# A vision tower on one core: the order of ScalarE's work in the mixing stage, and the engine that makes the block keys of the convolution attention

## The chip, the cores and the metric

The kernel runs on one core of one Trainium2 chip, as one launch. The metric is the device time in microseconds. A core has TensorE (PE in the profile: matrix products and transposes into PSUM), VectorE (DVE), ScalarE (ACT), GpSimd (POOL) and SyncE (SP, which issues the DMAs). Each engine runs its own list of instructions in order, and the lists meet in semaphores only: an instruction that waits holds up all that is queued behind it on its engine.

## The reference, cut to what matters

Sixteen images of 49 tokens with 256 features pass through a tokenizer and four blocks of an attention part and a feed-forward part, each behind a layer normalisation. The change touches two of these parts. The attention of block 2 convolves its scores over the heads and over neighbouring keys before the softmax:

```python
Q = (query @ Wq.T + bq).reshape(b, s, h, dh).transpose(0, 2, 1, 3)
K = (query @ Wk.T + bk).reshape(b, s, h, dh).transpose(0, 2, 1, 3)
scores = jnp.einsum('bhqd,bhkd->bhqk', Q, K) / np.sqrt(dh).astype(np.float32)
x = scores.transpose(0, 2, 1, 3).reshape(b * s, h, s)
x = lax.conv_general_dilated(x, conv_w, window_strides=(1,), padding=[(KS // 2, KS // 2)], ...)
x = x + conv_b[None, :, None]
weights = jax.nn.softmax(scores, axis=-1)
```

The feed-forward part of block 3 mixes each token with the one before it (called "mixing" here):

```python
xr = mu_r * x + (1.0 - mu_r) * x_prev
xk = mu_k * x + (1.0 - mu_k) * x_prev
r = jax.nn.sigmoid(jnp.einsum('btc,dc->btd', xr, W_r))
k = jnp.einsum('btc,dc->btd', xk, W_k)
k_act = jnp.square(jax.nn.relu(k))
out = r * jnp.einsum('btc,dc->btd', k_act, W_v)
```

## The kernel before, in words

Everything is float32 in the two stages. Two images make a tile: an image fills 49 of the 64 slots of half a tile, so a tile has 128 rows, 98 of them valid. There are eight tiles, worked on in four steps (`STEPS`) of two tiles, called lanes (`LANES`, index `l`); lane 0 uses the first four PSUM banks, lane 1 the last four.

**Rounds.** Each stage gives each of PE, ACT and DVE a generator `steps(nxt, cur)`: the first half of the work for step `nxt` beside the second half for step `cur`. `rounds` (L146) runs steps(0, None), steps(1, 0), steps(2, 1), steps(3, 2) and steps(None, 3). The order of the lines in a generator is the order of the engine's queue. A `yield` only says how the last round of one stage is interleaved with the first round of the next. GpSimd has a plain loop over the steps.

**The convolution attention** (`conv_stage`, L1571). For step `nxt`: PE projects keys and queries of both lanes (L1617), DVE adds the key bias into a zero-padded tile `kpad` (L1726) and bias and scale into `qT` (L1731). Then come the *block keys*: one tensor-by-tensor product of `kpad` with a mask of heads, 128 x 896 elements, spreads the keys of eight heads into block-diagonal weights (L1685, helper `block_keys`). There are two of them per lane, c = 0 ("kbd_lo") on DVE and c = 1 ("kbd_hi") on GpSimd, so four per step and sixteen in the stage. PE needs both of a lane for the raw scores (L1645); ACT copies these out (L1677); PE mixes heads and neighbours with a banded matrix (L1602). In the same rounds the softmax of step `cur` goes on: DVE adds the bias (L1713), takes the maximum (L454) and subtracts it (L455), ACT takes the exponential (L460), PE turns the weights (L472) and weighs the values (L487), DVE normalises (`normalise`, L496 to L502), PE turns the result (L508), projects it (L520), DVE adds it to the tokens (L529, L531).

In DVE's queue the order is: softmax of `cur`, L1726 and L1731 of `nxt`, block keys c = 0 of both lanes of `nxt`, `normalise` of `cur`, normalised tokens of the step after (L395), the additions of `cur`. In PE's queue the turn of `cur` (L508) stands in front of the raw scores of `nxt` (L1645). GpSimd's queue has only the small powers of the layer normalisation (L386, L389) and the block keys c = 1, which wait for `kpad`.

**Mixing** (`mix_stage`, L2199). PE's queue in a round: the key product of `cur` for both lanes (L2244), the gate products of `cur` per lane (L2252, lane by lane behind DVE's product L2315 of the step before), the turn of the normalised tokens of `nxt` (L427), the value products of `cur` (L2263). ACT copies the turned tokens of `nxt` into `shifted` (L2273, one per lane), rectifies the keys of `cur` (L2278), squares them (L2281), and takes the sigmoid of the gates (L2286). DVE makes the mixed inputs of `nxt` from `shifted` (L2304, L2306, L2308: three instructions for the keys and three for the gates, for each lane, twelve in all), the normalised tokens of the step after (L395), and then multiplies gate and value of `cur` (L2315) and adds (L2318). SyncE stores the finished tokens.

Of the kernel before, what the change touches and what calls it, by code (L numbers as in the profile page):

```python
# [19 lines left out]
SLOT = 64  # L20
PAIR = 2
TILES = IMAGES // PAIR
LANES = 2
STEPS = TILES // LANES
VALID = PAIR * TOK
D = 256
# [53 lines left out]
def after(i):  # L80

    return i + 1
# [6 lines left out]
def spread(ap, axis, n):  # L89

    out = ap.unsqueeze(axis)
    shape = list(out.shape)
    shape[axis] = n
    return out.broadcast_to(shape)
# [40 lines left out]
def lanes(i):  # L135

    return range(LANES) if i is not None else ()
# [19 lines left out]
def build(nc, a, out):  # L157
    with ExitStack() as ctx:
# [3 lines left out]
        def sem(name):  # L162
            return ctx.enter_context(nc.semaphore(name))
# [3 lines left out]
        def bank(lane, k):  # L167
            return ps[:, 4 * lane + k, :]
# [118 lines left out]
        def need(eng, group):  # L287

            eng.wait_ge(loaded[group], 16 * len(loads[group]))
# [36 lines left out]
        shifted = cut.take([P, LANES, DC * PAIR, SLOT + 1])  # L326
# [41 lines left out]
        def all_read(dve, room, steps=STEPS):  # L368

            dve.wait_ge(room["room"], room.base + LANES * steps + LANES)  # L370
# [91 lines left out]
        def clear_probs(dve, probs):  # L462

            chain = Chain(dve, early)
            chain.link(nc.vector.memset(probs, 0.0))
# [1105 lines left out]
        def conv_stage():  # L1571
# [5 lines left out]
            s = Shared(norm_sems, NORMS.index("conv"))  # L1577
            t = Shared(attention_sems, ATTENTIONS.index("conv"))
            room = Shared(room_sems, ROOMS.index("conv"))
            e = {k: sem("conv_" + k) for k in ("clear", "band", "qT", "kpad",  # L1580
                                               "raw_psum", "raw")}


            def kbd(lane, c):


                n = PAIR * HPC * KPAD
                return v["kbd"][:, lane, c * n:(c + 1) * n].rearrange("p (b k h) -> p b k h", b=PAIR, h=HPC)
# [93 lines left out]

            def block_keys(eng, i, l, c, name):
                eng.wait_ge(e["kpad"], after(i))
                (nc.vector if name == "kbd_lo" else nc.gpsimd).tensor_tensor(  # L1685
                    kbd(l, c), spread(kpad[:, l, c], 3, HPC), spread(spread(head_mask[:], 1, KPAD), 1, PAIR),
                    ALU.mult).then_inc(t[name], 1)

            def vector(dve, before):
                need(dve, "conv")  # L1690
                clear_probs(dve, probs)


                chain = Chain(dve, early)
                for s3 in range(3):
                    n = chain.add(nc.vector.tensor_tensor(mix[:, s3], spread(taps[:, :, s3], 2, KOUT),
                                                          spread(shifts[:, s3], 1, HEADS), ALU.mult))
                chain.wait(n)
                chain.link(nc.vector.tensor_tensor(mix[:, 0], mix[:, 0], mix[:, 1], ALU.add))
                nc.vector.tensor_tensor(mix[:, 0], mix[:, 0], mix[:, 2], ALU.add).then_inc(e["band"], 1)  # L1700
                first, second = Chain(dve, early), Chain(dve, late_part)

                def steps(nxt, cur):
                    if nxt is None:
                        all_read(dve, room, steps=STEPS - 1)
                    norm_start(dve, s, first, nxt)
                    yield
                    for l in lanes(cur):
                        dve.wait_ge(t["scores"], t.done(cur, l))

                        w = HEADS * KOUT
                        for k0, nb, bk in ((0, BLOCKS_A, 0), (BLOCKS_A, BLOCKS - BLOCKS_A, 1)):
                            n = second.add(nc.vector.tensor_tensor(  # L1713
                                scores[:, l, :, k0 * KOUT:(k0 + nb) * KOUT].rearrange("p o (j k) -> p j o k", k=KOUT),
                                bank(l, 2 + bk)[:, 0:nb * w].rearrange("p (j o k) -> p j o k", o=HEADS, k=KOUT),
                                spread(spread(cbias[:], 2, KOUT), 1, nb), ALU.add))
                        second.wait(n)
                        softmax_shift(dve, t, second, scores[:, l, :, 0:TOK], probs[:, l, :, 0:TOK], cur, l)
                    yield
                    if nxt is not None:  # L1720
                        dve.wait_ge(t["qk_psum"], t.done(nxt, 0))
                        dve.wait_ge(e["clear"], 2)
                        k, q = (bank(z, 1)[:, 0:2 * LANES * VALID].rearrange("p (m l b k) -> p m l b k", m=DC, l=LANES, b=PAIR)
                                for z in range(2))
                        for c in range(DC):
                            last = nc.vector.tensor_scalar(kpad[:, :, c, :, 1:TOK + 1], k[:, c], cbk[:, c:c + 1],  # L1726
                                                           None, ALU.add)
                        last.then_inc(e["kpad"], 1)
                        dve.wait_ge(t["qk_psum"], t.done(nxt, 1))
                        for c in range(DC):  # L1730
                            last = nc.vector.tensor_scalar(images(v["qT"][:, :, c]), q[:, c], cbq[:, c:c + 1],  # L1731
                                                           float(HD) ** -0.5, ALU.add, ALU.mult)
                        last.then_inc(e["qT"], 1)
                    for l in lanes(nxt):
                        block_keys(dve, nxt, l, 0, "kbd_lo")
                    yield
                    for l in lanes(cur):
                        normalise(dve, t, second, cbv, cur, l)

                    yield  # L1740
                    yield
                    norm_finish(dve, s, nxt)
                    for l in lanes(cur):
                        residual(dve, t, room, second, cbo, cur, l)
                    if nxt is None:
                        all_read(dve, room)

                return rounds(dve, steps, before)

            def gpsimd(pool):  # L1750
                need(pool, "conv")


                pool.wait_ge(norm_sems["stats"], NORMS.index("conv") * TILES)
                nc.gpsimd.memset(kpad, 0.0).then_inc(e["clear"], 1)
                nc.gpsimd.memset(raw, 0.0).then_inc(e["clear"], 1)
                for i in range(STEPS):
                    norm_powers(pool, s, i)
                    for l in range(LANES):
                        block_keys(pool, i, l, 1, "kbd_hi")  # L1760
            return dict(tensor=tensor, scalar=scalar, vector=vector, gpsimd=gpsimd)


# [435 lines left out]
        def mix_stage():  # L2199
# [11 lines left out]
            s = Shared(norm_sems, NORMS.index("mix"))  # L2211
            room = Shared(room_sems, ROOMS.index("mix"))
            e = {k: sem("mix_" + k) for k in ("shifted", "r", "k", "r_psum", "k_psum", "opened", "kact",
                                              "v_psum", "positive", "h")}
# [53 lines left out]

            def scalar(act, before):
                def steps(nxt, cur):  # L2270
                    for l in lanes(nxt):
                        act.wait_ge(s["xT_psum"], s.done(nxt, l))
                        nc.scalar.copy(shifted[:, l, :, 1:], bank(l, 0)[:, 0:D].rearrange("p (q t) -> p q t", t=SLOT)  # L2273
                                       ).then_inc(e["shifted"], 1)
                    yield
                    if cur is not None:
                        act.wait_ge(e["k_psum"], after(cur))
                        nc.scalar.activation(positive, bank(0, 1)[:, 0:DC * LANES * VALID].rearrange("p (c t) -> p c t", c=DC),  # L2278
                                             ACT.Relu).then_inc(e["positive"], 1)
                        act.wait_ge(e["positive"], after(cur))  # L2280
                        nc.scalar.activation(kact2.rearrange("p c l (b s) -> p c (l b) s", b=PAIR)[:, :, :, 0:TOK],  # L2281
                                             positive.rearrange("p c (q s) -> p c q s", s=TOK), ACT.Square
                                             ).then_inc(e["kact"], 1)
                    for l in lanes(cur):
                        act.wait_ge(e["r_psum"], done(cur, l))
                        nc.scalar.activation(opened[:, l], bank(l, 2)[:, 0:D], ACT.Sigmoid).then_inc(e["opened"], 1)  # L2286

                return rounds(act, steps, before)
# [195 lines left out]
```

## Time and profile before

| what | value |
|---|---|
| median of 3 runs | 738.46 us (736.65 to 741.26) |
| the profiled execution's own time | 736.78 us |
| its span in the trace | 735.0 us |
| mean granted clock of TensorE in it | 0.911 of full |
| PE busy | 609.5 us (83%) |
| DVE busy | 427.3 us (58%) |
| ACT busy | 225.4 us (31%) |
| POOL busy | 168.8 us (23%) |
| chain that ended last | PE 51%, DVE 28%, POOL 7%, issue 6%, ACT 5%, DMA 1% |

The span is the time from the first to the last instruction in the trace; the time adds what lies around it, 1.8 us here. Busy shares are means over nine stages. The chain that ended last is followed back from the last instruction: at each step to what released it, or to the instruction ahead of it on its engine. The convolution stage lies at about 421 to 520 us of the span, the mixing stage at about 685 to 733 us.

### The profile page before, as it was taken

What the parts mean: (1) busy time and instruction counts of PE and PEld (TensorE: products, weight loads), DVE (VectorE), ACT (ScalarE), POOL (GpSimd) and SP (SyncE); (2) the same over time, 40 slices, a digit from 0 to 9 for tenths busy, and PEclk for the clock granted to TensorE, in tenths of its full rate; (3) what the DMA queues carried; (4) which work ended last, traced back from release to release, by engine and by line L of the source; (5) the groups of instructions that cost most, each with busy time, mean ns of one, the idle gap of its engine ahead of it and who ended that gap; (6) DMA issues with size and microseconds to landing.
All of it is one profiled execution on the core that took longest, in us unless ns stands there. A gap on an engine that the chain in (4) does not pass through costs nothing.

```text
span 735.0 us, 11236 instructions
## 1 busy us (share of the span) xinstructions
PE 609.5 (83%) x4335; PEld 444.8 (61%) x4335; DVE 427.3 (58%) x978; ACT 225.4 (31%) x492; POOL 168.8 (23%) x243
## 2 busy tenths in 40 slices
PE   7999788899999984768758898898679986989576
PEld 4688565456666663445547777687446773656465
DVE  0377644111212135779975566955667587888866
ACT  1143322122222203335532224432322252544232
POOL 3010125300000044655422042301112003222210
PEclk9999868999999995789989999998959898999789
DMA  9991041411111129410000000000000000000001
GB/s 292 307 418 55 1 172 66 136 29 44 43 44 44 44 71 296 135 30 0 2 0 1 1 3 2 2 2 2 1 0 1 0 1 0 1 1 2 0 12 33
DMA packets 29764, 42.15 MB, mean 57 GB/s; under 512 B 6913, under 2 KB 24209, under 8 KB 28562
## 3 DMA queue, kind: packets, MB, share of 16 engines
q1 hardware_dynamic: 28178, 37.26, 15.0%
q0 software_dynamic: 1536, 4.20, 1.8%
q8 instruction: 35, 0.57, 0.3%
q14 instruction: 15, 0.12, 0.1%
HBM read 33.30 MB, written 8.14 MB: 56 GB/s over the span
## 4 chain that ended last, share of the span: by engine, by line
PE 51%; DVE 28%; POOL 7%; issue 6%; ACT 5%; DMA 1%; SPq 0%; DVEq 0%; ACTq 0%; POOLq 0%
PE ps L1024 9%; PE ps L1045 5%; PE ps L1645 3%; PE ps L586 2%; DVE arena L1685 2%; PE ps L749 2%; PE ps L1818 2%; DVE smax L454 2%; POOL x_slots L1200 2%; PE ps L487 2%; DVE arena L455 2%; PE ps L2085 2%; PE ps L1837 2%; DVE stat L376 2%; PE ps L990 2%
## 5 line engine op out<-in xcount | busy, mean ns | idle before, releaser
L386 POOL TENSOR_TENSOR rstd<-meanvar,eps 128x1 f32<-128x1 f32 x64 | 12.2, 190 | 282.2 <-DVE meanvar L381 282.2
L1024 PE MATMUL ps<-experts,xT 128*128 x160 | 72.2, 594 | 2.4 <-ACT xT L1086 2.4
L1175 DVE TENSOR_TENSOR on<-on,ps 128x512 f32<-128x512 f32 x20 | 13.8, 688 | 76.3 <-ACT on L1092 76.3
L432 ACT COPY xT<-ps 128x256 f32<-128x256 f32 x48 | 16.1, 375 | 114.0 <-PE ps L427 114.0
L1024 PEld LDWEIGHTS ps<-experts,xT 128*128 128x128 f32 x160 | 30.2, 190 | 32.6 <-issue 31.7
L427 PE MATMUL ps<-w_ident,xn 128*128 128x128 f32 x112 | 21.9, 314 | 31.2 <-DVE xn L395 31.1
L1210 POOL DMA_INDIRECT experts<-y_slots,slot_out x16 | 15.5, 970 | 132.1 <-DMA y_slots<-y 127.8
L427 PEld LDWEIGHTS ps<-w_ident,xn 128*128 128x128 f32 x112 | 13.6, 154 | 43.1 <-issue 32.3
L1045 PE MATMUL ps<-experts,oT 128*128 x160 | 38.1, 381 | 1.0 <-DVE y L1182 1.0
L1092 ACT ACTIVATE on<-ps 128x512 f32<-128x512 f32 x20 | 11.9, 597 | 87.7 <-PE ps L1024 87.7
L472 PE MATMUL ps<-w_ident,arena 128*128 128x128 f32 x192 | 27.5, 297 | 11.8 <-ACT arena L460 11.8
L389 POOL TENSOR_TENSOR rstd<-rstd,half_power 128x1 f32<-128x1 f32 x64 | 36.0, 563 | 5.0
L472 PEld LDWEIGHTS ps<-w_ident,arena 128*128 128x128 f32 x192 | 23.8, 153 | 16.5 <-ACT arena L460 13.0
L1818 PE MATMUL ps<-experts,arena 128*128 128x256 f32 x128 | 30.6, 400 | 2.8 <-DVE arena L1921 2.8
L395 DVE TENSOR_SCALAR xn<-h,meanvar,rstd 128x256 f32<-128x256 f32 x56 | 24.7, 472 | 13.8 <-POOL rstd L389 13.6
L1045 PEld LDWEIGHTS ps<-experts,oT 128*128 128x128 f32 x160 | 28.9, 191 | 4.7 <-issue 1.6
L1818 PEld LDWEIGHTS ps<-experts,arena 128*128 128x128 f32 x128 | 25.8, 202 | 8.9 <-issue 5.0
L449 ACT COPY vbd<-ps 49x128 f32<-49x128 f32 x96 | 25.4, 264 | 10.4 <-PE ps L438 8.6
L460 ACT ACTIVATE arena<-arena 128x784 f32<-128x784 f32 x24 | 20.7, 871 | 25.2 <-DVE arena L455 25.1
L487 PE MATMUL ps<-vbd,arena 128*64 128x34 f32 x768 | 27.4, 232 | 1.1 <-ACT arena L478 0.7
L2140 POOL TENSOR_TENSOR arena<-arena,w_head_mask 128x784 f32<-128x784 f32 x8 | 18.0, 2273 | 44.4 <-ACT arena L2131 44.4
L487 PEld LDWEIGHTS ps<-vbd,arena 128*64 128x64 f32 x768 | 25.6, 145 | 4.4 <-ACT arena L478 3.9
(274 smaller groups left out, 1381.6 us busy)
## 6 DMA issues: line engine op xcount, KB each, us to landing
experts<-in_moe_up SPq DMA_DIRECT2D x8, 1024.0 KB, 14.5
experts<-in_moe_down SPq DMA_DIRECT2D x8, 512.0 KB, 15.6
x_slots<-padded SPq DMA_DIRECT2D x1, 2560.0 KB, 10.0
arena<-x_slots SPq DMA_DIRECT2D x20, 128.0 KB, 2.2
y_slots<-y SPq DMA_DIRECT2D x20, 128.0 KB, 1.7
experts<-in_q_w SPq DMA_DIRECT2D x2, 1024.0 KB, 6.1
arena<-in_patches SPq DMA_DIRECT2D x3, 512.0 KB, 6.4
arena<-in_patches SPq DMA_DIRECT2D x1, 1536.0 KB, 10.0
```

Of the source, the lines that this page charges most:

```text
L389: nc.gpsimd.tensor_tensor(rstd[:, lane, 1:2], rstd[:, lane, 0:1], half_power[:, 0:1], ALU.pow).then_inc(s["rstd"], 1)
L395: nc.vector.tensor_scalar(xn[:, lane] if into is None else into[:, tile_of(i, lane)], h[:, tile_of(i, lane)], meanvar[:, lane, 0:1], rstd[ ...
L427: mm = pe.transpose(bank(lane, 0)[:, c * P:(c + 1) * P], x[:, c * P:(c + 1) * P], ident[:])
L449: last = nc.scalar.copy(vbd[SLOT * j:SLOT * j + TOK, lane, b, :, j, 0:HD], v[:, :, j])
L460: nc.scalar.activation(probs, probs, ACT.Exp, scale=scale).then_inc(s["probs"], 1)
L472: mm = pe.transpose(bank(lane, 2 + q // 4)[:, (q % 4) * P:(q % 4 + 1) * P], flat[:, q * P:(q + 1) * P], ident[:])
L487: mm = pe.matmul(bank(lane, 2)[SLOT * b:SLOT * (b + 1), q * 2 * VW:(q + 1) * 2 * VW], pT[:, lane, q, SLOT * b:SLOT * (b + 1)], vbd[:, lane ...
L1024: mm = pe.matmul(ps[half_of(g), 4 + 2 * (i % 2) + side, 0:FF], xgT[:, i % 2, c, half_of(g)], by_expert[:, owners[i * SIDES + g], at:at + F ...
L1045: mm = pe.matmul(ps[half_of(g), 1, 0:D], madeT[:, i % 2, f, half_of(g)], by_expert[:, owners[i * SIDES + g], at:at + D], start=(f == 0), s ...
L1645: mm = pe.matmul(bank(l, b)[c * SLOT:(c + 1) * SLOT, j * TOK:(j + 1) * TOK], lhs, v["qT"][:, l, c, SLOT * b:SLOT * b + TOK], start=True, s ...
L1818: mm = pe.matmul(bank(l, 1)[:, 0:D], wT[:, l, k], mvv[:, k], start=(k == 0), stop=(k == SC - 1))
L2140: (nc.vector if name == "kbd_lo" else nc.gpsimd).tensor_tensor(kbd(l, c), spread(images(v["kT"][:, l, c]), 2, HPC), spread(spread(head_mas ...
```

## The change

In the convolution stage DVE makes all four block keys of a step, lane by lane (c = 0 and c = 1 of lane 0, then of lane 1), at the place in its queue where it made two. GpSimd makes none. In the mixing stage ACT's rectifying and squaring of step `cur` stand in front of its copies of step `nxt` in each round; the `yield` stands behind the copies as before, and the first and the last round keep their order. What is computed stays the same.

```diff
--- before.py
+++ after.py
@@ -1682,7 +1682,7 @@
 
             def block_keys(eng, i, l, c, name):
                 eng.wait_ge(e["kpad"], after(i))
-                (nc.vector if name == "kbd_lo" else nc.gpsimd).tensor_tensor(
+                nc.vector.tensor_tensor(
                     kbd(l, c), spread(kpad[:, l, c], 3, HPC), spread(spread(head_mask[:], 1, KPAD), 1, PAIR),
                     ALU.mult).then_inc(t[name], 1)
 
@@ -1733,6 +1733,7 @@
                         last.then_inc(e["qT"], 1)
                     for l in lanes(nxt):
                         block_keys(dve, nxt, l, 0, "kbd_lo")
+                        block_keys(dve, nxt, l, 1, "kbd_hi")
                     yield
                     for l in lanes(cur):
                         normalise(dve, t, second, cbv, cur, l)
@@ -1756,8 +1757,6 @@
                 nc.gpsimd.memset(raw, 0.0).then_inc(e["clear"], 1)
                 for i in range(STEPS):
                     norm_powers(pool, s, i)
-                    for l in range(LANES):
-                        block_keys(pool, i, l, 1, "kbd_hi")
             return dict(tensor=tensor, scalar=scalar, vector=vector, gpsimd=gpsimd)
 
 
@@ -2268,11 +2267,6 @@
 
             def scalar(act, before):
                 def steps(nxt, cur):
-                    for l in lanes(nxt):
-                        act.wait_ge(s["xT_psum"], s.done(nxt, l))
-                        nc.scalar.copy(shifted[:, l, :, 1:], bank(l, 0)[:, 0:D].rearrange("p (q t) -> p q t", t=SLOT)
-                                       ).then_inc(e["shifted"], 1)
-                    yield
                     if cur is not None:
                         act.wait_ge(e["k_psum"], after(cur))
                         nc.scalar.activation(positive, bank(0, 1)[:, 0:DC * LANES * VALID].rearrange("p (c t) -> p c t", c=DC),
@@ -2281,6 +2275,11 @@
                         nc.scalar.activation(kact2.rearrange("p c l (b s) -> p c (l b) s", b=PAIR)[:, :, :, 0:TOK],
                                              positive.rearrange("p c (q s) -> p c q s", s=TOK), ACT.Square
                                              ).then_inc(e["kact"], 1)
+                    for l in lanes(nxt):
+                        act.wait_ge(s["xT_psum"], s.done(nxt, l))
+                        nc.scalar.copy(shifted[:, l, :, 1:], bank(l, 0)[:, 0:D].rearrange("p (q t) -> p q t", t=SLOT)
+                                       ).then_inc(e["shifted"], 1)
+                    yield
                     for l in lanes(cur):
                         act.wait_ge(e["r_psum"], done(cur, l))
                         nc.scalar.activation(opened[:, l], bank(l, 2)[:, 0:D], ACT.Sigmoid).then_inc(e["opened"], 1)
```

## Rows read from the trace of the kernel before

**Rows 1.** Stretch, length, PE, weight loads, DVE, ACT, POOL busy, granted clock, DMA, GB/s.

```profile
420.00:510.00 90.00, 76.88 (x1192) 67.94 (x1193) 59.57 (x108) 32.08 (x74) 22.93 (x24) 0.91 0.01 2
```

**Rows 2.** The chain that ended last, convolution, second round: start, length, engine, line.

```profile
445.84 4.64 DVE arena L1685 x2
```

**Rows 3.** Timeline, second round, one block key each: start, length, engine, line, shapes.

```profile
445.26 1.73 POOL L1685 TENSOR_TENSOR arena<-arena,w_head_mask 128x896 f32<-128x896 f32 x1 [7.62 <-DVE arena L1726]
...
446.95 2.58 POOL L1685 TENSOR_TENSOR arena<-arena,w_head_mask 128x896 f32<-128x896 f32 x1
...
445.76 2.18 DVE L1685 TENSOR_TENSOR arena<-arena,w_head_mask 128x896 f32<-128x896 f32 x1
...
447.86 2.62 DVE L1685 TENSOR_TENSOR arena<-arena,w_head_mask 128x896 f32<-128x896 f32 x1
```

**Rows 4.** Block keys of the rope stage on DVE: shortest, median, longest in ns.

```profile
L2140 DVE TENSOR_TENSOR arena<-arena,w_head_mask x8: 975/1630/2289, 620.9 to 678.5; 128x784 f32<-128x784 f32 x8
```

**Rows 5.** Timeline, second round, around DVE's normalising (idle time and its releaser in brackets).

```profile
448.74 1.13 PE L438 MATMUL ps<-experts,xT 128*128 128x256 f32 x4
449.91 1.09 ACT L449 COPY vbd<-ps 49x128 f32<-49x128 f32 x4 [0.95 <-PE ps L438]
450.40 0.24 DVE L496 RECIPROCAL rden<-ps 128x16 f32<-128x16 f32 x1
...
451.62 0.44 PE L508 MATMUL ps<-w_ident,on 128*128 128x128 f32 x2 [1.75 <-DVE on L502]
```

**Rows 6.** Timeline, first round: block keys and the raw scores behind them.

```profile
430.31 4.12 DVE L1685 TENSOR_TENSOR arena<-arena,w_head_mask 128x896 f32<-128x896 f32 x2
...
431.94 2.31 PE L1645 MATMUL ps<-arena 128*64 128x49 f32 x72 [0.61 <-DVE arena L1685]
...
434.48 2.31 PE L1645 MATMUL ps<-arena 128*64 128x49 f32 x72 [0.24 <-DVE arena L1685]
```

**Rows 7.** Mixing, third and fourth round, and the first sigmoid of the stage.

```profile
708.92 1.28 ACT L2286 ACT_TABLE_LOAD   x1
...
718.41 1.49 PE L2244 MATMUL ps<-padded,experts 128*128 128x196 f32 x8
...
720.29 1.97 PE L2252 MATMUL ps<-experts,padded 128*128 128x256 f32 x8 [0.40 <-DVE arena L2315]
...
722.52 0.65 ACT L2273 COPY padded<-ps 128x256 f32<-128x256 f32 x2 [5.46 <-PE ps L427]
...
724.19 2.00 PE L2263 MATMUL ps<-experts,padded 128*128 128x256 f32 x8 [1.49 <-ACT padded L2281]
...
725.48 0.36 DVE L2308 TENSOR_TENSOR padded<-arena 128x196 f32<-128x196 f32 x1
...
726.03 1.49 PE L2244 MATMUL ps<-padded,experts 128*128 128x196 f32 x8
...
726.70 0.41 DVE L2315 TENSOR_TENSOR arena<-arena,ps 128x256 f32<-128x256 f32 x1
```

**Rows 8.** Mixing, who waited for whom: us in total, times, longest us.

```profile
PE ps L2263 <- ACT padded L2281: 4.5, 3, 1.5
...
DVE arena L2315 <- PE ps L2263: 1.8, 1, 1.8
```

**Rows 9.** Timeline, raw scores of the second, third and fourth round, both lanes together.

```profile
453.07 5.96 PE L1645 MATMUL ps<-arena 128*64 128x49 f32 x144
...
477.89 5.62 PE L1645 MATMUL ps<-arena 128*64 128x49 f32 x144
...
502.37 6.90 PE L1645 MATMUL ps<-arena 128*64 128x49 f32 x144
```

**Rows 10.** Busy time in stretches with the granted clock: first round, and start of the fourth's raw scores.

```profile
431.90:434.30 2.40, 2.31 (x72) 2.18 (x72) 2.40 (x1) 0.80 (x3) 1.58 (x1) 1.00 0.03 7
...
499.00:502.40 3.40, 1.09 (x6) 0.53 (x6) 2.56 (x7) 1.38 (x5) 0.00 (x0) 0.81 0.00 0
502.40:505.90 3.50, 3.50 (x67) 3.50 (x68) 0.00 (x0) 0.37 (x1) 0.00 (x0) 0.50 0.02 5
```

## The prediction, made before the changed kernel was run

> **What bounds the kernel now.** I read the busy times by stretch first. In the convolution stage PE is busy for 76.88 of 90 us and DVE for 59.57 [rows 1]: neither is full, so the stage is bound by hand-overs, and the chain that ended last has to say which. In the second round it goes through DVE's block keys without a break, 4.64 us [rows 2]; the third and fourth rounds have the same piece of 4.64 us and the first has one too, so all four sets of keys lie on the path. The single keys come next [rows 3]. GpSimd's first key starts at 445.26 and lasts 1.73; DVE's first starts at 445.76 and lasts 2.18, to 447.94. GpSimd's second lasts 2.58 and ends at 449.53; DVE's second ends at 450.48. Both DVE keys thus end 0.95 us after a GpSimd key has ended (446.99 and 449.53): the two engines take turns here, and do not share at half speed. The same kind of product on 784 elements on DVE in the rope stage takes from 975 ns to 2289 ns [rows 4], again one that got its turn and one that waited.
>
> What follows the keys shows what they hold up. PE ends its values at 449.87 and then stands idle 1.75 us for DVE's normalising, which starts at 450.40, right behind the keys [rows 5].
>
> For mixing, the question is whether ACT's late squares cost anything. PE did wait for them before its value products three times, 4.5 us in all; but DVE waited for the value products only once, 1.8 us, in the last round [rows 8], where the change alters nothing. Within a middle round DVE goes from the copies at 722.52 through its mixed inputs (the last key product of lane 1 ends at 725.84) to L2315 at 726.70 [rows 7], and it waits for nobody in front of it, although the value products end at 726.19. PE's gate products at 720.29 wait for DVE's L2315, not for ACT [rows 7]. So the loop is L2315, gate products, turn, copies, twelve DVE products, L2315; the squares are beside it.
>
> **The block keys, rounds two to four.** First the price of a key that has DVE's ports to itself. No conv key ran alone, so I bound it: at least the 0.95 us behind GpSimd's end [rows 3], at most the shortest conv key on record, 1.57 us (the first round's pair lasts 4.12 [rows 6], its second 2.62 as in [rows 3], 0.07 overlapping). The nearest row is the shortest rope key, 975 ns for 784 elements [rows 4]. A product of 196 elements takes 0.36 us [rows 7]; the slope is (0.975 - 0.36) / 588 = 1.05 ns per element, so 896 elements take 0.975 + 112 x 0.00105 = 1.09 us. I take 1.09. DVE's second key starts 0.08 us before the first has ended [rows 3], so four in a row take 4 x 1.09 - 3 x 0.08 = 4.12 us. Before, the two took 450.48 - 445.76 = 4.72 [rows 3]. DVE therefore makes twice the keys in 0.60 us less, and normalising starts 0.60 earlier.
>
> The Trainium skill, page "VectorE: DVE Perf Modes", section on the TRN2 errata, prices a float32 tensor-by-tensor product at (N + 151) / 0.96 ns, which is 1.09 us for 896 elements as well, but with four whole durations end to end that is 4.36 us; the saving would be 0.36 a round and the whole sum -0.8 instead of -1.6. The 0.08 overlap of rows 3 decides for the smaller figure.
>
> Do the 0.60 us reach the path? PE is idle from 449.87 to 451.62 and would now turn at 451.02, so there are still 1.15 us of idle: DVE stays the last. ACT's copy of values ends at 451.00 [rows 5], before the turn would end at 451.46, so ACT isn't late either. The raw scores stand behind the turns in PE's queue, with all keys long there. In full: 3 x -0.60 = -1.8 us.
>
> **The first round.** There is no step `cur`, so PE waits for keys alone. Lane 0 had its two from two engines: DVE's ended at 431.88 and PE began at 431.94 [rows 6]. Now lane 0 needs two DVE keys in a row, 430.31 + 2 x 1.09 - 0.08 = 432.41, so PE starts at 432.47, 0.53 later. All four end at 430.31 + 4.12 = 434.43, as before. But a lane's raw scores take 2.31 [rows 6], so lane 1 starts at 434.78 instead of 434.48: +0.3 us.
>
> **GpSimd's side.** It loses eight keys of 2.2 us on average. What is left in its queue, the powers of the norm, waits for DVE's statistics; nobody else waits. Nothing gained, nothing lost; the added waits on DVE are for `kpad`, which DVE itself wrote before `qT`, so they are met.
>
> **Mixing.** ACT's order in rounds two to four: the keys of `cur` are ready when the key product ends, 718.41 + 1.49 = 719.90. Rectify and square take about 1.02 us (from the end of the copies, 723.17, to PE's start behind them, 724.19), done by about 721.0; the turned tokens arrive at 722.52 [rows 7], so the copies are not delayed. What hides the two is the gate product (1.97 us) and the turn; without that cover they would cost 1.0 us a round. The value products move from 724.19 to about 722.8, right behind the turn, and end 1.4 us earlier. The next key product starts at 726.03, but its input is only ready at 725.84 [rows 7]: at most 0.15 us to gain. In rounds two and three even that isn't passed on, since the gate products wait for L2315; in front of the last round it is, because the end runs through key product, gate products and values. I take -0.1. The table load of 1.28 us at 708.92 [rows 7] comes with the first sigmoid, which still is behind the copies of that round; copies, load and two sigmoids (as long as the copies, by estimate) make 0.65 + 1.28 + 0.65 = 2.6 us, and L2315 comes 4.2 us behind the start of the copies. Nothing.
>
> **The sum**: -1.8 + 0.3 - 0.1 = -1.6 us. On the profiled execution: 736.78 - 1.6 = 735.2. That execution lies at the low end of the runs shown; the median is 738.46, and 738.46 - 1.6 = 736.9. With three runs spread over 4.6 us I put the forecast between, at 736.0 us.
>
> **Rival 1: the clock comes back.** PE's raw scores ran at a reduced granted clock in rounds two to four: 5.96, 5.62 and 6.90 us [rows 9], against 2 x 2.31 = 4.62 for the two lanes in the first round at a granted 1.00; the stretch from 502.40 was granted 0.50, that is 1.2 instead of 2.4 GHz, after one in which PE was busy for only 1.09 of 3.40 us [rows 10]. The excess is 1.34 + 1.00 + 2.28 = 4.6 us. If the idle time being 0.6 shorter spares it, the time is 736.0 - 4.6 = 731.4. Against it: PE would still be idle most of the time between its values and the raw scores. Part of it may come, or go the other way where low stretches fall otherwise. The Trainium skill ("TensorE: Matmul & The Clock Gate", "HAM oscillation") has it that gaps between bursts of products put the clock back, again and again; by it a shorter gap helps, and this rival is that rule. Chance 0.13 for most of it.
>
> **Rival 2, slower: a key costs more on DVE.** The conv key writes runs of eight heads where the rope key writes runs of 49. If it really costs the 1.57 us bound, four take 4 x 1.57 - 0.24 = 6.04: +1.32 in each of three rounds, +1.92 in the first, 5.9 us in all, and 736.0 + 1.6 + 5.8 = 743.4 us. The sign turns where 3 x (4k - 4.96) + (4k - 4.36) = 0, at k = 1.20. Against it: both keys of rows 3 end 0.95 us after GpSimd's. Chance 0.09.
>
> **Rival 3: no gain at all.** DVE is early but PE or ACT is late by something the trace hides behind the keys (the values on ACT, the turn's copy), or the first round's loss and clock stretches that fall elsewhere eat the 1.6: 737.6 us by the middle of my two bases. Chance 0.20. **Rival 4: mixing gains**, if the value products were the last arrival in front of L2315 after all: 1.4 us in three rounds, 4.2 us, 731.8. Against it, DVE never idles there. Chance 0.03.
>
> **The numbers.** Forecast 0.55, rival 1 0.13, rival 2 0.09, rival 3 0.20, rival 4 0.03. The range runs from near rival 1 (732.0) over both bases and rival 3 to 740.0, above the median with nothing gained plus 1.5 us of clock stretches; it leaves out most of rival 2 and the far end of rivals 1 and 4. One per cent, about what a measurement of this kernel can tell from no change, is 7.4 us: below 731.1 counts as faster, above 745.8 as slower. Only rival 1 or 4 with something on top reach the one (0.06), only rival 2 with more on top the other (0.03).
>
> **What would show it.** Right: sixteen DVE keys of about 1.1 us and none on GpSimd; a set of four in about 4.1 us; L496 starting about 4.0 us after the first key instead of 4.64; lane 0's raw scores in the first round 0.5 later; the raw scores of one round following those of the round before (24.8 and 24.5 us by rows 9) by about 0.6 less, plus what the clock does; PE no longer waiting for L2281 and L2315 starting as far behind the copies as before (4.2 us). Wrong: keys above 1.2 us; L508 released by something else than DVE; L2273 released by ACT's own L2281 instead of PE's turn; or a clock level in raw scores or gate products that moves a round by more than a microsecond.

## The result

| what | before | after |
|---|---|---|
| median of 18 runs | 739.41 us (736.65 to 741.91) | 734.22 us (728.89 to 738.37) |
| ratio after to before | | 0.992, 95% interval 0.9895 to 0.9944 |
| profiled execution, time and span | 736.78, 735.0 us | 733.33, 731.5 us |
| mean granted clock | 0.911 | 0.910 |
| DVE, POOL busy | 427.3, 168.8 us | 425.5, 150.9 us |

The change makes the kernel 0.8% faster, 5.2 us by the medians. The changed kernel's median lies inside the forecast range, and the change inside the one per cent, but the gain is three times the 1.6 us of the sum.

**The keys in the profile after.** The first view is the changed kernel's block keys by line (count, shortest, median, longest in ns); the second is the timeline of its second round (start, length, engine, line; in brackets the idle time and what ended it).

```profile
L1685 DVE TENSOR_TENSOR arena<-arena,w_head_mask x16: 1079/1082/1086, 433.8 to 500.2; 128x896 f32<-128x896 f32 x16
```

```profile
449.33 4.08 DVE L1685 TENSOR_TENSOR arena<-arena,w_head_mask 128x896 f32<-128x896 f32 x4
...
452.31 1.13 PE L438 MATMUL ps<-experts,xT 128*128 128x256 f32 x4
453.34 0.25 DVE L496 RECIPROCAL rden<-ps 128x16 f32<-128x16 f32 x1
453.48 1.09 ACT L449 COPY vbd<-ps 49x128 f32<-49x128 f32 x4 [0.92 <-PE ps L438]
...
454.56 0.44 PE L508 MATMUL ps<-w_ident,on 128*128 128x128 f32 x2 [1.12 <-DVE on L502]
...
456.01 5.95 PE L1645 MATMUL ps<-arena 128*64 128x49 f32 x144
```

All sixteen keys take 1.08 us, where the two that DVE made in this round took 2.18 and 2.62 beside GpSimd's [rows 3]. DVE's set, four keys now and two before, takes 4.08 instead of 4.72, normalising starts 4.01 behind the first key instead of 4.64, and PE's idle time in front of L508 is 1.12 instead of 1.75 [rows 5]: 0.63 us a round, all of it on the path. But the raw scores behind it still take 5.95 us.

**The first round**, same view:

```profile
433.78 4.08 DVE L1685 TENSOR_TENSOR arena<-arena,w_head_mask 128x896 f32<-128x896 f32 x4
...
435.97 4.41 PE L1645 MATMUL ps<-arena 128*64 128x49 f32 x144 [1.16 <-DVE arena L1685]
...
440.17 3.18 PE L1602 MATMUL ps<-arena 128*64 128x96 f32 x72
```

PE starts 2.19 behind the first key, 0.56 later than before [rows 6]. The two lanes then run on as one piece of 4.41 us, not 2 x 2.31, so L1602 starts 6.39 behind the first key; before, it started 436.62 - 430.31 = 6.31 behind it. The loss is 0.08, not 0.30.

**Mixing after.** The lines are numbered one lower or elsewhere: L2272 and L2275 rectify and square, L2280 copies, L2262 are the value products, L2243 is the key product, L2307 DVE's mixed input in front of it, L2314 DVE's gate times value. PEld is PE's loading of weights. Fourth round and waits:

```profile
719.14 0.65 ACT L2280 COPY padded<-ps 128x256 f32<-128x256 f32 x2 [1.53 <-PE ps L427]
719.16 1.90 PE L2262 MATMUL ps<-experts,padded 128*128 128x256 f32 x8
...
722.52 1.59 PE L2243 MATMUL ps<-padded,experts 128*128 128x196 f32 x8 [1.46 <-DVE padded L2307]
...
723.32 0.41 DVE L2314 TENSOR_TENSOR arena<-arena,ps 128x256 f32<-128x256 f32 x1
```

```profile
PEld ps L2243 <- DVE padded L2307: 5.6, 3, 1.9
...
DVE arena L2314 <- PE ps L2262: 1.8, 1, 1.8
```

The value products moved from 724.19 - 722.52 = 1.67 us behind the copies to 0.02. PE's wait for the squares (4.5 us [rows 8]) is gone, and in its place PE waits for DVE's mixed inputs, three times 1.46 = 4.4 us in front of its matmuls: the wait has only moved to another place. From the start of the copies to gate times value it is 4.18 us in both kernels. The copies are still released by PE's turn.

**Where the time went.** Three stretches, each from one of DVE's statistics instructions (L381) to the same one a stage later: the convolution, and the two stages behind it, called memory and rope. Columns: stretch, length, PE, weight loads, DVE, ACT, POOL busy, granted clock, DMA, GB/s. Before:

```profile
424.26:513.01 88.75, 78.34 (x1232) 69.43 (x1231) 59.13 (x103) 32.05 (x73) 21.41 (x20) 0.91 0.01 2
513.01:608.09 95.08, 80.11 (x432) 58.98 (x428) 68.07 (x155) 28.83 (x54) 11.60 (x24) 0.87 0.00 1
608.09:683.14 75.05, 63.27 (x453) 39.55 (x453) 63.52 (x104) 29.43 (x67) 23.89 (x24) 0.95 0.00 1
```

After:

```profile
427.74:513.55 85.81, 76.95 (x1232) 68.58 (x1231) 57.19 (x112) 32.05 (x73) 4.33 (x12) 0.93 0.01 2
513.55:606.47 92.92, 78.03 (x424) 57.97 (x420) 67.87 (x155) 28.82 (x54) 11.59 (x24) 0.87 0.00 1
606.47:679.78 73.31, 63.06 (x461) 40.50 (x461) 63.39 (x104) 29.44 (x67) 23.87 (x24) 0.98 0.00 1
```

The convolution is 2.9 us shorter, memory 2.2 and rope 1.7, though nothing was changed in the last two. The stages ahead were 3.5 us longer in the profiled execution after (this stretch starts at 427.74 against 424.26), also untouched code. More than the order of work is at play.

### The profile page after: what moved, and what is told of

It is laid out like the page before. It is cut to its first block, busy times and chain, and to the rows that moved or that the text cites. A ratio compares the mean times of both kernels' runs of the same rounds, so it can differ in the third digit from the quotient of the medians.

```text
span 731.5 us, 11236 instructions
## 1 busy us (share of the span) xinstructions
PE 608.1 (83%) x4335; PEld 445.1 (61%) x4335; DVE 425.5 (58%) x986; ACT 225.8 (31%) x492; POOL 150.9 (21%) x235
## 4 chain that ended last, share of the span: by engine, by line
PE 54%; DVE 27%; POOL 6%; issue 6%; ACT 5%; DMA 2%; SPq 0%; DVEq 0%; ACTq 0%; POOLq 0%
PE ps L1024 9%; PE ps L1045 5%; PE ps L984 3%; PE ps L1645 3%; PE ps L749 2%; PE ps L990 2%; DVE arena L1685 2%; PE ps L1817 2%; DVE smax L454 2%; PE ps L487 2%; DVE stat L376 2%; POOL rstd L389 2%; DMA arena<-in_patches 2%; PE ps L472 2%; PE ps L520 2%
## 5 line engine op out<-in xcount | busy, mean ns | idle before, releaser
L386 POOL TENSOR_TENSOR rstd<-meanvar,eps 128x1 f32<-128x1 f32 x64 | 12.1, 190 | 333.1 <-DVE meanvar L381 333.0
L1210 POOL DMA_INDIRECT experts<-y_slots,slot_out x16 | 15.5, 966 | 132.5 <-DMA y_slots<-y 128.2
L389 POOL TENSOR_TENSOR rstd<-rstd,half_power 128x1 f32<-128x1 f32 x64 | 36.0, 563 | 5.0
L395 DVE TENSOR_SCALAR xn<-h,meanvar,rstd 128x256 f32<-128x256 f32 x56 | 24.7, 471 | 13.4 <-POOL rstd L389 13.2
## 6 DMA issues: line engine op xcount, KB each, us to landing
x_slots<-padded SPq DMA_DIRECT2D x1, 2560.0 KB, 10.1
```

The costliest lines, as they stand in the source:

```text
L389: nc.gpsimd.tensor_tensor(rstd[:, lane, 1:2], rstd[:, lane, 0:1], half_power[:, 0:1], ALU.pow).then_inc(s["rstd"], 1)
L395: nc.vector.tensor_scalar(xn[:, lane] if into is None else into[:, tile_of(i, lane)], h[:, tile_of(i, lane)], meanvar[:, lane, 0:1], rstd[ ...
```

## The experiments

Two theories. **Order**: only the 1.7 to 1.8 us of earlier normalising is real, the rest chance or mixing. **Clock**: the gap on PE behind the values sets how much of what follows runs at 1.2 instead of 2.4 GHz, so a microsecond off the gap is worth more than one. "The gap" is the idle time of PE in front of its turn (L508) from here on: 1.75 us before, 1.12 after.

**The two halves apart.** The convolution part alone:

```diff
-                (nc.vector if name == "kbd_lo" else nc.gpsimd).tensor_tensor(
+                nc.vector.tensor_tensor(
```

> The convolution part alone: DVE makes all sixteen block keys, the mixing stage keeps the order of the kernel before. My theory (the change's worth lies in the convolution stage, the mixing part is beside the loop): as fast as the changed kernel within the spread, a ratio near 0.992 to the kernel before, of which 1.7 us is the shorter set of keys and the rest a different share of time at the reduced clock. Rival (the mixing part brings what my sum lacked, 3 to 4 us): a ratio of 0.997 to 0.998, only the 1.6 us of the sum.

Measured: 729.84 us against 736.93, ratio 0.9905 (0.9872 to 0.9938). The whole gain is here. The mixing part alone, its edit in words instead of code:

```diff
-   copies of nxt (L2273); yield; rectify, square of cur
+   rectify, square of cur; copies of nxt; yield
```

> The mixing part alone: ScalarE rectifies and squares in front of the copies, GpSimd still makes half of the block keys. My theory: no difference, ratio 0.999 to 1.001, the value products 1.4 us earlier and L2315's distance from the copies unchanged at 4.2 us. Rival (mixing brings 3 to 4 us): ratio 0.995.

Measured: 738.34 against 736.93, ratio 1.000 (0.9972 to 1.0029). Mixing brings nothing that can be told from no change. The convolution stretch of these two executions, the changed one first, then the one with GpSimd's keys:

```profile
423.13:509.21 86.08, 77.22 (x1232) 68.72 (x1231) 57.21 (x111) 32.08 (x73) 4.33 (x12) 0.93 0.01 2
424.50:514.61 90.11, 79.92 (x1232) 70.57 (x1231) 59.16 (x103) 32.05 (x73) 21.42 (x20) 0.90 0.01 2
```

The second has the convolution code of the kernel before, which took 88.75: its length differs by 1.4 us between two executions, at a granted clock of 0.90 and 0.91.

**Does it hang on 0.6 us of DVE's time?** One memset of 0.66 us, as its trace has it, in front of the normalising:

```diff
+                    if nxt is not None and cur is not None:
+                        nc.vector.memset(filler[:], 0.0)
                     yield
                     for l in lanes(cur):
                         normalise(dve, t, second, cbv, cur, l)
```

> The changed kernel with a DVE memset of about 0.6 us between the block keys and the normalising in rounds two to four of the convolution, so that the normalising starts as late as before; the rest is the changed kernel. If the whole gain hangs on those 0.6 us (directly and through the clock), the time comes back to the kernel before: ratio 0.998 to 1.002. If the gain comes from GpSimd's silence or from the mixing part, it stays near 0.992.

Measured: 736.99 against 736.93, ratio 0.9982 (0.9955 to 1.0008). PE's gap is back at 1.82 us and the gain is gone, with GpSimd still silent and mixing still changed. In the same session the convolution part without a pad gave 0.9905. Two such memsets, the second waiting for the first to end:

```diff
+                        for _ in range(2):
+                            second.link(nc.vector.memset(filler[:], 0.0))
```

> The changed kernel with 1.35 us of DVE memsets between keys and normalising in rounds two to four, twice the earlier pad. If a microsecond there costs a microsecond: 2 us above the single pad, ratio 1.001. If the clock multiplies it, as between the changed kernel and the single pad (6 thousandths for 0.66 us in three rounds): 1.003 to 1.006.

Measured: 743.88 against 740.92, ratio 1.0041 (1.001 to 1.0072). The gap in the second round and the convolution stretch, with one pad, then with two (L508 is L509 here):

```profile
456.17 0.44 PE L509 MATMUL ps<-w_ident,on 128*128 128x128 f32 x2 [1.82 <-DVE on L503]
428.66:517.93 89.27, 78.31 (x1232) 69.77 (x1231) 59.02 (x114) 32.07 (x73) 4.33 (x12) 0.91 0.01 2
```

```profile
456.47 0.44 PE L509 MATMUL ps<-w_ident,on 128*128 128x128 f32 x2 [2.88 <-DVE on L503]
427.37:520.85 93.48, 79.61 (x1231) 70.32 (x1231) 61.41 (x117) 32.02 (x73) 4.34 (x12) 0.89 0.01 2
```

The steps are not equal: the first adds 0.70 us to the gap of each of the three rounds, 2.1 us in all, the second 1.06, 3.2 in all, because of the wait between the memsets. The stretch grew from 85.81 to 89.27 and 93.48, by 3.5 and 4.2 us, and its granted clock fell from 0.93 to 0.91 and 0.89. So each step cost more than the idle time that it put in. The kernel's ratio went from 0.992 (0.9894 when measured again, 0.9905 for the convolution part alone) to 0.998 and 1.004.

**The gap filled.** Eight transposes that nobody reads, five in front of the first lane's turn, three in front of the second's, in the kernel before and in the changed one:

```diff
                     for l in lanes(cur):
+                        if nxt is not None:
+                            for _ in range((5, 3)[l]):
+                                pe.transpose(bank(l, 3)[:, 2 * P:3 * P], ident[:], ident[:])
                         heads_turn(pe, t, cur, l)
```

> The kernel before, with eight transposes of the identity that nobody reads in PE's gap of each round of the convolution (five ahead of the first turn L508, three between the two turns), so PE is idle about 0.7 us there instead of 2.4. DVE's timing is untouched. If the changed kernel's gain above 1.7 us comes from the reduced clock in the raw scores behind this gap, filling the gap brings it without the change: raw scores of 4.7 us instead of 5.6 to 6.9 and a ratio of 0.993 to 0.995. If the clock does not mind a gap of that size, or the low stretches only move elsewhere: 0.999 to 1.002.

Measured: 730.8 against 740.92, ratio 0.9889 (0.9856 to 0.9923), more than expected, and at least as much as the change itself brought. Its second round, timeline:

```profile
452.24 0.71 PE L1635 MATMUL ps<-w_ident 128*128 128x128 f32 x5
454.16 0.44 PE L508 MATMUL ps<-w_ident,on 128*128 128x128 f32 x2 [1.21 <-DVE on L502]
454.44 0.49 PE L1635 MATMUL ps<-w_ident 128*128 128x128 f32 x3
455.25 0.44 PE L508 MATMUL ps<-w_ident,on 128*128 128x128 f32 x2 [0.32 <-DVE on L502]
455.62 4.41 PE L1648 MATMUL ps<-arena 128*64 128x49 f32 x144
```

The transposes are shorter than I had reckoned and leave 1.21 + 0.32 us of idle time, not 0.7, but the raw scores take 4.41 us in all three rounds instead of 5.96, 5.62 and 6.90 [rows 9]. That is 5.25 us, and the convolution stretch fell from 88.75 to 83.51, by 5.24: the stage's gain is the raw scores at full clock. The median moved by more, 10.1 us. Memory and rope, where nothing was changed, took 93.00 + 73.37 = 166.4 us in this execution against 170.1 before; that is taken up below.

The same in the changed kernel:

> The changed kernel with the same eight transposes. DVE reaches its normalising 0.64 us earlier, so the five now nearly fill the gap. If the gap's clock is the extra: the same as the changed kernel less what low clock is left in its raw scores (3 x 1.3 us), ratio 0.986 to 0.989, and 1.7 us below the filled kernel before. If not: 0.991 to 0.993.

Measured: 730.61 against 740.92, ratio 0.9867 (0.9827 to 0.9907). The convolution stretch of the filled kernel before, then of the filled changed kernel:

```profile
426.29:509.80 83.51, 75.70 (x1255) 67.06 (x1255) 59.14 (x104) 32.00 (x73) 21.44 (x20) 0.98 0.01 2
```

```profile
427.72:509.41 81.69, 75.47 (x1255) 66.95 (x1255) 57.19 (x111) 31.95 (x73) 4.33 (x12) 0.98 0.01 2
```

With the clock equal at 0.98, the change is worth 83.51 - 81.69 = 1.82 us: the order of work by itself, and what the rows of the changed kernel give, 3 x 0.63 - 0.08 = 1.81. Of the changed kernel's 2.94 us in its stage, 1.8 are the order, and the remaining 1.1 I put down to the clock. The medians of the two filled kernels do not show the 1.8: they lie 0.2 us apart, and their intervals overlap. In this execution memory took 94.77 us at a granted 0.84, against 93.00 at 0.87 in the other filled kernel, which gives the 1.8 back. The 1.7 us that I expected between these two kernels is thus seen in the stage and not in the kernel's time.

**How much is chance.** The changed kernel again:

> The changed kernel once more, unaltered, in the same session as the two others, as a second sample of the clock's part: median 729 to 736 us, ratio 0.989 to 0.994. The order of work alone would give 0.9975; if the ratio came out above 0.996, the part of the clock in the first result was chance.

Measured: 733.36 against 740.0, ratio 0.9894 (0.9853 to 0.9935), so the first result holds. Its profiled execution took 739.12 us, the longest of its six:

```profile
428.80:513.48 84.68, 75.85 (x1231) 66.81 (x1231) 57.18 (x111) 31.95 (x73) 4.33 (x12) 0.94 0.01 2
513.48:610.43 96.95, 82.66 (x432) 62.58 (x428) 67.88 (x154) 29.01 (x54) 11.42 (x24) 0.84 0.00 1
610.43:685.50 75.07, 63.30 (x453) 39.57 (x453) 63.50 (x104) 29.44 (x67) 23.88 (x24) 0.95 0.00 1
```

The same code spent 84.68 us here against 85.81 in the convolution, but 96.95 against 92.92 in memory and 75.07 against 73.31 in rope, at a granted clock of 0.84 and 0.95 against 0.87 and 0.98. So the 3.9 us that memory and rope seemed to gain in the first comparison lie within what one kernel does from one execution to the next.

**What held DVE up.** GpSimd makes products of the keys' size again, into a tile that nobody reads. The product's operands are shortened here:

```diff
+                        if nxt > 0:
+                            dve.wait_ge(made, done(nxt - 1, LANES - 1))
 ...
+                    for l in range(LANES):
+                        pool.wait_ge(e["kpad"], after(i))
+                        nc.gpsimd.tensor_tensor(unread, kpad[:, l, 1], head_mask, ALU.mult).then_inc(made, 1)
+                        pool.wait_ge(made, done(i, l))
```

> The changed kernel, and GpSimd again makes two products of the keys' size per step from the same inputs, into a tile that nobody reads; DVE still makes all four. Nothing but the engines' shared access to SBUF can hold DVE up. My theory (one waits for the whole instruction of the other): the set on DVE grows from 4.08 to 6.5 to 7.5 us, single keys of 1.08 beside ones of 2.2 to 2.6, and the kernel gets slower than the kernel before, ratio 1.005 to 1.015. Rival (what made the set short was that DVE need not pass kpad to another engine): 4.1 us and 0.992.

Measured: 743.34 against 740.0, ratio 1.0058 (1.0028 to 1.0088). Second round, first the sets and then the single products:

```profile
449.30 4.27 POOL L1765 TENSOR_TENSOR unread<-arena,w_head_mask 128x896 f32<-128x896 f32 x2 [7.68 <-DVE arena L1729]
449.80 6.73 DVE L1686 TENSOR_TENSOR arena<-arena,w_head_mask 128x896 f32<-128x896 f32 x4
```

```profile
449.30 1.73 POOL L1765 TENSOR_TENSOR unread<-arena,w_head_mask 128x896 f32<-128x896 f32 x1 [7.68 <-DVE arena L1729]
...
451.11 2.46 POOL L1765 TENSOR_TENSOR unread<-arena,w_head_mask 128x896 f32<-128x896 f32 x1
...
449.80 2.18 DVE L1686 TENSOR_TENSOR arena<-arena,w_head_mask 128x896 f32<-128x896 f32 x1
...
451.90 2.62 DVE L1686 TENSOR_TENSOR arena<-arena,w_head_mask 128x896 f32<-128x896 f32 x1
454.45 1.08 DVE L1686 TENSOR_TENSOR arena<-arena,w_head_mask 128x896 f32<-128x896 f32 x1
455.45 1.08 DVE L1686 TENSOR_TENSOR arena<-arena,w_head_mask 128x896 f32<-128x896 f32 x1
```

DVE's set went from 4.08 to 6.73 us, though its keys wait for nothing that GpSimd makes (the wait added on DVE is for GpSimd's products of the round before, which ended some 20 us earlier): it is the shared access that costs. The two keys beside GpSimd's products take 2.18 and 2.62 us, as in [rows 3], and the two behind them 1.08. The Trainium skill ("SBUF — State Buffer", "Who interferes with whom") says that a VectorE instruction with two SBUF inputs contends with a GpSimd instruction that reads SBUF, and calls the lock on the shared ports an exclusive one. The trace agrees: DVE's first key ends 0.95 us behind GpSimd's first product, and its second 0.95 us behind the second.

**A version that beats both.** The line and rope attentions split their keys in the same way. All on DVE, the edit shortened:

```diff
-                (nc.vector if name == "kbd_lo" else nc.gpsimd).tensor_tensor(     (lines, rope)
+                nc.vector.tensor_tensor(
-                        block_keys(pool, ..., l, 1, "kbd_hi")                     (lines, rope)
+                        block_keys(dve, ..., l, 1, "kbd_hi")
```

> The changed kernel, and the block keys of the line attention and of the rope attention on DVE too, none on GpSimd. In the rope stage a set of keys ends 4.6 us after its start before (GpSimd's second), four DVE keys of 0.975 us with 0.08 overlap end after 3.7 us: 0.9 us less in each of four rounds, and the normalised tokens behind them no longer take 1.92 us instead of 0.73. If the port rule carries over: 3 to 6 us faster than the changed kernel, ratio 0.984 to 0.988 to the kernel before. If the longer DVE queue becomes the bound there: no better than the changed kernel, 0.992 or above.

Measured: 719.95 against 736.93, ratio 0.9772 (0.9738 to 0.9806): 17 us below the kernel before, and 10 below the convolution part alone (729.84 in the same session), where I had given this step 3 to 6. The line stage alone:

> The changed kernel with the block keys of the line attention on DVE too; the rope stage keeps GpSimd's half. The kernel with all keys on DVE was 17 us faster than the kernel before; its trace has the line stage 7.4 us shorter and the rope stage 2.9 us shorter than the changed kernel's. If the stages add up: 7 to 9 us below the changed kernel, ratio 0.980 to 0.983. If the line stage's share was the clock of that execution: 0.985 to 0.992.

Measured: 723.66 against 740.92, ratio 0.9784 (0.9753 to 0.9816), a little more than expected; most of the step is the line stage, which took 86.02 us in this trace and 94.34 in the changed kernel's. Its second round, changed kernel first:

```profile
317.15 3.18 DVE L1354 TENSOR_TENSOR arena<-arena,w_line_mask 96x784 f32<-96x784 f32 x2 [0.34 <-ACT arena L1343]
317.20 4.51 POOL L1354 TENSOR_TENSOR arena<-arena,w_line_mask 96x784 f32<-96x784 f32 x2 [5.17 <-ACT arena L1343]
...
320.25 3.04 DVE L1220 SCALAR_TENSOR_TENSOR h<-experts,share,h 128x256 f32<-128x256 f32 x4
...
326.77 0.20 POOL L386 TENSOR_TENSOR rstd<-meanvar,eps 128x1 f32<-128x1 f32 x1
...
327.73 0.41 DVE L395 TENSOR_SCALAR xn<-h,meanvar,rstd 128x256 f32<-128x256 f32 x1 [1.80 <-POOL rstd L389]
```

```profile
311.36 3.63 DVE L1354 TENSOR_TENSOR arena<-arena,w_line_mask 96x784 f32<-96x784 f32 x4 [0.34 <-ACT arena L1343]
314.91 1.78 DVE L1220 SCALAR_TENSOR_TENSOR h<-experts,share,h 128x256 f32<-128x256 f32 x4
...
317.79 0.19 POOL L386 TENSOR_TENSOR rstd<-meanvar,eps 128x1 f32<-128x1 f32 x1 [7.47 <-DVE meanvar L381]
```

In the line stage GpSimd's queue holds the keys, then the fetches of expert results (L1210), then the norm powers (L386) that DVE waits for. They came 326.77 - 317.15 = 9.6 us behind the first key; without the keys in front, 317.79 - 311.36 = 6.4. In the changed kernel DVE's second statistics end at 324.37, and GpSimd is 2.4 us late for them; without the keys it waits for them. Over the stage DVE's wait for the powers (L395 behind L389) fell from 7.8 to 2.8 us, 5.0 of the 8.3 by which the stage got shorter. The rest is not taken apart: DVE's additions (L1220) behind its keys also fell from 3.04 to 1.78 us, and the stage's granted clock rose from 0.82 to 0.87. The fetches stand between keys and powers in two rounds only. I had priced the shared access and not the queue behind the keys. With the filled gap on top:

> All block keys of the three attentions on DVE, and the eight unread transposes in PE's gap of the convolution. If the two gains are independent: the ratio of the kernel with all keys on DVE (0.977) times that of the filled changed kernel against the changed one (0.987 / 0.992 = 0.995), 0.972. If the saved clock is given back in the memory stage: 0.977.

Measured: 718.2 against 740.0, ratio 0.969 (0.9662 to 0.9717), the fastest of these kernels, a little below the 0.972 of two gains that add.

## Why the prediction was right, and where its size was off

**The block keys: right to a hundredth.** I took 1.09 us for a key from the shortest rope key; it takes 1.08. The set of 4.12 came out at 4.08, the idle time of 1.15 at 1.12, and DVE stayed the last to arrive in front of PE's turn. Three rounds of 0.63 make 1.9 where I had 1.8. Four whole durations end to end, the other sum in the prediction, would be 4.36 (4.33 with the measured key); keys in a row do overlap. Rival 2, a key of 1.57 us, is ruled out.

**The first round: right in kind, 0.22 us too dear.** PE started 0.56 later, as forecast, but I added two pieces of 2.31 behind it; run together they take 4.41, and 0.08 is left of the 0.30.

**Mixing: right.** Forecast -0.1; from the first key product to the end of DVE's last addition it took 731.89 - 703.74 = 28.15 before and 728.49 - 700.37 = 28.12 after, and alone it measured 1.000. Its interval, some 2 us either way, can't tell the 0.1 from nothing, but it leaves no room for rival 4. GpSimd's side was right too. Rival 3, no gain at all, falls with the interval of the result: nothing was late behind the keys.

**The sum: order right, total too small.** The order of work is worth 1.82 us by the two filled kernels, against the 1.6 of the sum. The medians moved by 5.2 (and 6.6 in the second session). The step that failed is the one that set the clock aside as a rival with a chance of 0.13 "for most of it", against which it said: "PE would still be idle most of the time between its values and the raw scores". It is, and its raw scores are still slow, 5.95 us; but a part of the clock came back. The prediction says that "part of it may come", and yet put that part at nothing in the sum. In the profiled execution the raw scores of the three rounds fell from 18.48 to 17.87 us together, the fourth round's alone from 6.90 to 5.96, and the stage gained 1.1 us beyond the order; in the second execution of the changed kernel, where it gained 2.3 beyond it, the second round's raw scores ran at full speed:

```profile
457.59 4.41 PE L1645 MATMUL ps<-arena 128*64 128x49 f32 x144
...
480.21 5.65 PE L1645 MATMUL ps<-arena 128*64 128x49 f32 x144
...
504.08 5.66 PE L1645 MATMUL ps<-arena 128*64 128x49 f32 x144
```

Rival 1's mechanism was right, its price of 4.6 us near what filling the gap brought (5.2 in the stage), and its chance too low; I should have added a part of it to the forecast.

That 734.22 lies 1.8 us from the forecast of 736.0 is partly luck. The forecast started from 737.6, and the 18 runs put the kernel before at 739.41: the low start made up for half of the gain that the sum lacked.

**Open.** The gap alone does not decide the clock of a round. In the second execution of the changed kernel it was 1.11 us in all three rounds, and one ran its raw scores in 4.41 us, the others in 5.65 and 5.66. The pads and the fill show that a longer gap costs more than its length and that a filled one gives full speed; how much a shortening by 0.63 us gives is seen as a mean only. The convolution stretch took 85.81, 84.68, 86.08, 85.84 and 84.74 us in the five traces with all its keys on DVE and neither pad nor transposes nor GpSimd's unread products, and 88.75 and 90.11 in the two of the old order: 4.0 us less in the mean, 1.8 of them the order and 2.2 the clock.

The rest of the 5.2 to 6.6 us lies in stages that were not changed. Memory and rope took 166.2 to 166.5 us together in six traces (the first of the changed kernel, its convolution part alone, both pads, the filled kernel before, GpSimd's unread products), 172.0 to 172.1 in three (the second of the changed kernel, mixing alone, lines on DVE), and 170.1 and 168.2 in the kernel before and the filled changed one, all with the granted clock. Both traces of the old order without transposes are long, 170.1 and 172.0; of the new order's, two are short (the first, and the convolution part alone) and two long (the second, and lines on DVE). Whether the change makes the short form more frequent isn't shown by so few. The filled kernel before, whose median moved by 10.1 us, gained 5.2 in the convolution stage and had the short form behind it.

## What to carry to other kernels

Before splitting a two-input product between VectorE and GpSimd, look whether the trace shows each waiting for the other: two engines taking turns give a slower pair than one engine alone, and everything behind GpSimd's share in its queue waits too. When a change shortens an idle gap of TensorE, price the slow products behind the gap as well, in parts and not as all or nothing. And a gap that can't be closed can be bridged with a few unread transposes: 5.2 us in the stage here, and a ratio of 0.989 for the kernel before; on top of the change they brought less, from 0.989 to 0.992 down to 0.987. Compare a stage at equal clock, since the kernel's time alone hid 1.8 us.

## What the runs showed of the hardware that was not expected

- Eight transposes of 1.2 us busy in all, leaving about 1.5 us of idle time, kept the granted clock up: 0.98 over the stage instead of 0.91, raw scores of 4.41 instead of 5.6 to 6.9 us.
- The changed kernel's span varies by 9.4 us over 18 runs (727.1 to 736.5 us), and with it the mean granted clock, 0.919 in the shortest and 0.904 in the longest.
- Idle time added in front of PE's turn cost more than itself: 2.1 us over three rounds made the stage 3.5 us longer, another 3.2 us made it 4.2 longer, at a granted clock of 0.93, 0.91 and 0.89.
- DVE and GpSimd on two-input products: 1.08 us for one alone on DVE, sets of four at 4.08 alone and at 6.73 with two of GpSimd's beside them.
- Two stages whose code was the same in eleven traces took 166.2 to 172.1 us together, the short form at a granted clock of 0.87 and 0.98, the long one at 0.84 and 0.95.
